# Graph attention over 128 samples: the first eight samples transposed on TensorE, weights requested between loads of x

## The chip, the core and the metric

The kernel runs on one core of a Trainium2 chip. The core has a matrix engine (TensorE, PE in the profile; its weight loads are PEld), a vector engine (VectorE, DVE), a scalar engine (ScalarE, ACT), a general engine (GpSimd, POOL) and a queue engine (SyncE, SP), which here issues every DMA. Each engine works through its own instructions in order and waits on semaphores that others raise. The metric is the device time of one launch in microseconds.

## The reference

128 samples of 128 rows and 384 features go through one attention layer with six heads of 64. `adj` is a mask of 128 x 128 for each sample. The inputs are float32; the biases are not zero.

```python
h = relu(layernorm(x))                       # over the 384 features, eps 1e-5
q, k, v = heads(h @ Wq + bq), heads(h @ Wk + bk), heads(h @ Wv + bv)
scores = einsum('bhqd,bhkd->bhqk', q, k) / 8 + where(adj, 0, -9e15)
ctx = einsum('bhqk,bhkd->bhqd', softmax(scores), v)
out = x + ctx @ Wf + bf
```

## The kernel before

The kernel walks over the samples in steps `s`, one for each sample, from `START` = -12 to the end; steps before 4 and at the end are written out, the rest is a loop of eight steps. Every engine has its own `step` function, and within it the order in which the calls stand is the order in which that engine works: there is no scheduler. Leads and lags (`LEAD_M` = 12 for row moments, `LEAD_N` = 11 for norms, `LEAD_B` = 10 and `LEAD_S` = 8 for the turn, `LAG_C` = 3 for the context) say which sample each call serves in step `s`.

A sample goes this way. SP loads x into a ring of four slots (`load_x`, lines 275 to 279; a slot is asked for again once the norm of four samples earlier is done). VectorE takes row moments (`row_moments`, 631), GpSimd makes two factors of them (`norm_factors`, 396), ScalarE applies them with the relu (`layer_norm`, 463). This gives `h_rows`, with rows on partitions. The projections need h with features on partitions, `hT`, and each of its values as a sum of two parts, `hT_hi` and `hT_lo`, since a product is made of three passes of matmuls (hi x hi, hi x lo, lo x hi; line 538).

The turn from `h_rows` to `hT` goes in pairs of samples by DMA: VectorE transposes 32 x 32 blocks (`turn_h_blocks`, 680), four DMAs write them to memory in another order (`turn_h_out`, 308), one brings them back (`turn_h_in`, 320), ScalarE copies them to `hT_hi` (`hT_to_hi`, 481), and GpSimd subtracts to get `hT_lo` (`hT_to_lo`, 426). There is one landing buffer for it.

Q and K are projected for groups of four samples, 512 columns at a time, in six tiles (`project_qk`, 583; two PSUM banks in turn). Each tile is drained by ScalarE (`drain_qk`, 488) and by VectorE (`qk_to_lo`, 688) into high and low parts. V (`project_v`, 572) and the scores (`scores`, 542) follow for each sample. Keys are padded: `k_parts` holds two heads side by side with zeros in the other's rows, for two groups. These zeros are made once by `zero_k` (240): group 0 at the very start, group 1 in step -5, each half by VectorE and half by ScalarE.

Then VectorE masks the scores and takes the maximum (`mask_and_max`, 645), ScalarE takes exponentials (`exps`, 472), VectorE inverts their sums (`invert_sums`, 666), GpSimd multiplies (`normalise`, 433), VectorE transposes blocks (`turn_blocks`, 672), DMAs turn them by way of memory (`turn_out`, `turn_in`), and TensorE makes contexts (`context`, 559) two samples at a time, in odd steps from step 3 on. `project_out` and `residual` finish a sample.

The weights are loaded by SP (`load_w`, 297): Wq and Wk in step -11, Wv in -9, Wf in -7, each split into high and low parts by ScalarE (line 519) and VectorE (line 725) in fixed steps (`SPLIT_HI_AT`, `SPLIT_LO_AT`). Raw weights lie in the space of `shared`, which later holds V, the probabilities and their blocks; so the trace names all of these `shared`.

Of the kernel before, what the change touches and what calls it, by code (L numbers as in the profile page):

```python
# [11 lines left out]
P = 128  # L12
RING = 8
GROUP = 4
# [13 lines left out]
def bass_preln_graph_attention(nc, x, adj, Wq, bq, Wk, bk, Wv, bv, Wf, bf, out):  # L28
# [23 lines left out]
    SPLIT_HI_AT = (START + 4, START + 4, START + 5, START + 6)  # L52
    SPLIT_LO_AT = (START + 5, START + 5, START + 6, START + 7)
    ZERO_AT = START + 7
    END = B + LAG_C

    with ExitStack() as ctx:
# [86 lines left out]
        hT_loaded = sem("hT_loaded")  # L144
        hT_hi_ready = sem("hT_hi_ready")
# [4 lines left out]
        k_zeroed = sem("k_zeroed")  # L150
# [89 lines left out]
        def zero_k(eng, group, e):  # L240

            to = k_zeros(group, e)
            ones_and_zeros = ident[k_rows(e), None, :].broadcast_to([D, to.shape[1], P])
            if e == 0:
                eng.tensor_scalar(to, ones_and_zeros, 0.0, None, ALU.mult).then_inc(k_zeroed, 1)
            else:
                eng.activation(to, ones_and_zeros, ACT.Copy, scale=0.0).then_inc(k_zeroed, 1)
# [20 lines left out]
        def _(sp):  # L268
# [39 lines left out]
            def turn_h_out(it, s):  # L308

                if not inside(it, s):  # L310
                    return
                read, made = [held(sp, v) for v in (pairs(it, s, 16), count(it, s, plus=1))]
# [7 lines left out]
            def turn_h_in(it, s):  # L320

                if not inside(it, s):
                    return
                split, out_there = [held(sp, v) for v in (pairs(it, s), pairs(it, s, 16 * Q, 16 * Q))]
# [31 lines left out]
            def step(it, s):  # L356
# [31 lines left out]
        def _(pool):  # L388
# [36 lines left out]

            def hT_to_lo(it, s):
                if not inside(it, s):
                    return
                wait(pool, hT_hi_ready, pairs(it, s, plus=1))
# [13 lines left out]
            def step(it, s):  # L443
                if isinstance(it, int) and s + LEAD_M < GROUP:
                    norm_factors(it, s + LEAD_M)
                add_bf(it, s - LAG_F)
                make_mask(it, s + 2)
                normalise(it, s)
                if not isinstance(it, int) or s + LEAD_M >= GROUP:
                    norm_factors(it, s + LEAD_M)  # L450
# [6 lines left out]
        def _(act):  # L457
# [3 lines left out]
            zero_k(act, 0, 1)  # L461
# [19 lines left out]
            def hT_to_hi(it, s):  # L481
                if not inside(it, s):
                    return
# [298 lines left out]
```

## Time and profile before

| what | us |
|---|---|
| median of 3 runs | 1124.05 (1123.31 to 1124.96) |
| the profiled execution, its own time | 1122.84 |
| its span, first to last instruction | 1121.0 |
| TensorE busy in the span | 1062.1 (95%) |
| VectorE busy | 865.4 (77%) |
| ScalarE busy | 698.3 (62%) |
| GpSimd busy | 649.7 (58%) |

The mean granted clock of TensorE is 0.991. The span is what instructions cover; the launch around it makes the difference of 1.8 us to the execution's own time. Times in rows are from the start of the span. A busy share is a mean over a start, a long loop and a tail, so stages have to be looked at apart.

### The profile page before, as it was taken

Reading aid. Unit: us, or ns where it says so; the run is one execution under the profiler, and the core shown is the slowest. Engines: PE = TensorE matmul, PEld = TensorE weight load, DVE = VectorE, ACT = ScalarE, POOL = GpSimd, SP = SyncE. Lnnn points to the kernel's source line nnn. Section 1 sums busy time; section 2 is a strip of 40 time slices with the busy share of each in tenths; the row PEclk is TensorE's granted clock in tenths of the full one; section 3 lists DMA queues with packets and bytes.
Section 4 is the critical chain, followed back from the end, with each engine's and each line's share of the span. In section 5 each row is a group of like instructions: output and inputs, shape, how many; then the busy total and the mean of one; then the engine's idle time right before and its main releaser. Section 6 shows DMA issues by size and latency. Waiting matters only on the chain.

```text
span 1121.0 us, 27666 instructions
## 1 busy us (share of the span) xinstructions
PE 1062.1 (95%) x6720; PEld 955.7 (85%) x6720; DVE 865.4 (77%) x2982; ACT 698.3 (62%) x2152; POOL 649.7 (58%) x1351
## 2 busy tenths in 40 slices
PE   0789999999999999999999999999999999999986
PEld 0568899899989989998998999999898999989975
DVE  5667878788787888878788787878878788887663
ACT  4555766666666666666666666666666666676541
POOL 3336566665656666575566656656566665655442
PEclk9899999999999999999999999999999999999998
DMA  7447777777877777787787787778778777867554
GB/s 220 108 116 212 214 214 224 212 230 212 223 215 211 225 211 227 217 220 215 207 222 219 218 230 206 225 207 225 215 219 233 196 231 211 223 206 212 142 160 136
DMA packets 200859, 231.74 MB, mean 207 GB/s; under 512 B 22912, under 2 KB 176256, under 8 KB 200832
## 3 DMA queue, kind: packets, MB, share of 16 engines
q1 hardware_dynamic: 200832, 231.43, 72.7%
q8 instruction: 10, 0.16, 0.1%
q14 instruction: 17, 0.14, 0.0%
HBM read 130.68 MB, written 100.66 MB: 206 GB/s over the span
## 4 chain that ended last, share of the span: by engine, by line
PE 86%; DMA 5%; DVE 3%; POOL 2%; SPq 1%; issue 1%; ACT 1%; DVEq 0%; POOLq 0%; ACTq 0%
PE ps_qk L538 33%; PE ps_v L538 18%; PE ps_out L538 16%; PE ps_sc L555 11%; PE ps_ctx L567 8%; DMA turned<-shared 2%; DMA shared<-turned 2%; POOL shared L439 1%; SPq L341 1%; DMA shared<-in_L_gnn_Wf_dram 1%; DVE shared L677 1%; DMA h_turned<-h_blocks 0%; ACT shared L477 0%; DVE shared L653 0%; POOL hT_lo L430 0%
## 5 line engine op out<-in xcount | busy, mean ns | idle before, releaser
L477 ACT ACTIVATE shared<-shared,neg_max 128x128 f32<-128x128 f32 x768 | 298.2, 390 | 290.0 <-DVE neg_max L653 290.0
L439 POOL TENSOR_SCALAR shared<-shared,inv_sum 128x128 f32<-128x128 f32 x768 | 269.5, 372 | 263.3 <-DVE inv_sum L670 263.3
L538 PE MATMUL ps_qk<-hT_hi,w_hi 128*128 128x512 f32 x576 | 231.2, 401 | 37.1 <-POOL hT_lo L430 35.4
L677 DVE STREAM_TRANSPOSE shared<-shared 128x768 f32<-128x768 f32 x128 | 125.3, 979 | 149.6 <-POOL shared L439 149.5
L538 PE MATMUL ps_qk<-hT_lo,w_hi 128*128 128x512 f32 x576 | 229.0, 398 | 0.0
L538 PE MATMUL ps_qk<-hT_hi,w_lo 128*128 128x512 f32 x576 | 228.0, 396 | 0.0
L653 DVE CUSTOM_DVE_ANT_0 shared<-ps_sc,mask 128x128 f32<-128x128 f32 x768 | 171.6, 286 | 3.5 <-issue 1.4
L496 ACT ACTIVATE k_parts<-ps_qk,bias_qk 64x512 fp32r<-64x512 f32 x192 | 131.2, 683 | 68.1 <-PE ps_qk L538 65.7
L538 PEld LDWEIGHTS ps_qk<-hT_hi,w_hi 128*128 128x128 f32 x576 | 109.2, 190 | 58.8 <-issue 31.1
L555 PE MATMUL ps_sc<-k_parts,q_parts 128*128 128x256 f32 x1152 | 157.3, 281 | 0.7 <-DVE neg_max L653 0.7
L694 DVE SCALAR_TENSOR_TENSOR k_parts<-ps_qk,bias_qk,k_parts 64x512 fp32r<-64x512 f32 x192 | 141.6, 737 | 16.3 <-ACT k_parts L496 14.6
L555 PEld LDWEIGHTS ps_sc<-k_parts,q_parts 128*128 128x128 f32 x1152 | 152.1, 188 | 1.2 <-DVE neg_max L653 1.1
L477 ACT ACTIVATION_READ_ACCUMULATOR shared<-shared,neg_max 128x1 f32 x768 | 143.6, 187 | 0.0
L538 PE MATMUL ps_v<-w_hi,hT_hi 128*128 128x384 f32 x384 | 137.3, 358 | 2.4 <-DVE shared L705 2.4
L538 PE MATMUL ps_out<-w_hi,cT_hi 128*128 128x384 f32 x384 | 130.6, 340 | 8.0 <-DVE cT_lo L662 5.6
L538 PEld LDWEIGHTS ps_qk<-hT_lo,w_hi 128*128 128x128 f32 x576 | 109.3, 190 | 27.7
L424 POOL TENSOR_TENSOR x_res<-x_res,bf_rows 128x384 f32<-128x384 f32 x128 | 129.1, 1008 | 5.2 <-DMA x_res<-in_x_dram 3.1
L538 PE MATMUL ps_v<-w_lo,hT_hi 128*128 128x384 f32 x384 | 130.4, 339 | 0.0
L538 PE MATMUL ps_v<-w_hi,hT_lo 128*128 128x384 f32 x384 | 130.3, 339 | 0.0
L538 PE MATMUL ps_out<-w_lo,cT_hi 128*128 128x384 f32 x384 | 130.0, 338 | 0.0
L538 PE MATMUL ps_out<-w_hi,cT_lo 128*128 128x384 f32 x384 | 129.9, 338 | 0.0
L538 PEld LDWEIGHTS ps_qk<-hT_hi,w_lo 128*128 128x128 f32 x576 | 109.3, 190 | 20.8
(39 smaller groups left out, 1713.6 us busy)
## 6 DMA issues: line engine op xcount, KB each, us to landing
turned<-shared SPq DMA_DIRECT2D x512, 96.0 KB, 2.7
shared<-turned SPq DMA_DIRECT2D x128, 384.0 KB, 3.5
x_in<-in_x_dram SPq DMA_DIRECT2D x128, 192.0 KB, 3.5
h_turned<-h_blocks SPq DMA_DIRECT2D x256, 96.0 KB, 2.0
hT_in<-h_turned SPq DMA_DIRECT2D x64, 384.0 KB, 5.1
x_res<-in_x_dram SPq DMA_DIRECT2D x128, 192.0 KB, 3.7
out_dram<-out_rows SPq DMA_DIRECT2D x128, 192.0 KB, 3.5
adj_in<-in_adj_dram SPq DMA_DIRECT2D x32, 64.0 KB, 3.1
```

The costliest lines, as they stand in the source:

```text
L341: sp.dma_start(turned[r, :, :, i, :].rearrange("j a n -> a j n"), blocks[i * W:(i + 1) * W, :].rearrange("a (j n) -> a j n", j=Q)).then_in ...
L424: pool.tensor_tensor(x_res[:, s % X_RING, :], x_res[:, s % X_RING, :], bf_rows[:], ALU.add).then_inc(x_bf_ready, 1)
L439: last = pool.tensor_scalar(probs[:, s % 2, h, :], probs[:, s % 2, h, :], inv_sum[:, h:h + 1], 1.0, ALU.mult, ALU.mult)
L477: last = act.activation(probs[:, s % 2, h, :], probs[:, s % 2, h, :], ACT.Exp, bias=neg_max[:, h:h + 1], scale=-1.0, accum_out=row_sum[:, ...
L496: act.activation(to, tile_bank(t)[rows, :].rearrange("p (j n) -> p j n", j=GROUP), ACT.Identity, bias=bias_qk[rows, kind * C + c:kind * C ...
L538: last = pe.matmul(o, lhsT, rhs, start=(n == 0), stop=(n == 3 * C - 1))
L555: last = pe.matmul(o, q_parts[:, a, c, g % 2, j:j + P], k_parts[:, g % 2, b, c, s % GROUP, :, :], start=(n == 0), stop=(n == 2))
L567: last = pe.matmul(ps_ctx[s % 2][o:o + D, (h // 2) * P:(h // 2 + 1) * P], v_rows[:, s % V_RING, h * D:(h + 1) * D], pT[:, s % 2, :, h, :], ...
L653: dve.tensor_tensor_reduce(probs[:, s % 2, h, :], head_scores(h), mask[:, s % 2, :], -ROOT, 3.0e38, ALU.add, ALU.min, neg_max[:, h:h + 1]) ...
L677: dve.transpose(blocks.rearrange("p (j h n) -> p h j n", j=Q, h=NH), probs[:, s % 2, :, :].rearrange("p h (j n) -> p h j n", j=Q)).then_in ...
L694: last = dve.scalar_tensor_tensor(to, tile_bank(t)[rows, :].rearrange("p (j n) -> p j n", j=GROUP), bias_qk[rows, kind * C + c:kind * C + ...
```

## The change

Samples 0 to 7 no longer go through memory to be turned. TensorE transposes their `h_rows`, 128 columns at a time against the identity `ident`, into the two PSUM banks that later hold contexts (`transpose_h`); ScalarE copies from there to `hT_hi` (`hT_first_to_hi`) and VectorE subtracts to get `hT_lo` (`hT_first_to_lo`), one sample at a time. GpSimd raises `hT_split` for them (`pass_on`). Samples from 8 on take the old way.

The weights are requested one at a time, in steps -11, -9, -7 and -5, with loads of x between them. The splits of weights stand at other places of the start (`split_w`). GpSimd makes the zeros of group 1, in two instructions with a wait for the first in between, after the norm factors of sample 7 (`zero_k_late`); group 0 stays with VectorE and ScalarE. Up to step 0, TensorE does V and scores ahead of the Q and K tiles of a step, and VectorE inverts sums and masks ahead of the tiles' low parts. The steps from 1 on keep their order on all engines.

```diff
+    BY_PE_FIRST = 2 * GROUP
+    EARLY = -GROUP - 1
...
             def turn_h_out(it, s):
 
-                if not inside(it, s):
+                if not inside(it, s) or s < BY_PE_FIRST:
                     return
...
                 if isinstance(it, int) and s == START + 1:
                     load_w(W_Q)
-                    load_w(W_K)
...
                 if isinstance(it, int) and s == START + 3:
-                    load_w(W_V)
+                    load_w(W_K)
...
+                    load_w(W_V)
+                if isinstance(it, int) and s == START + 7:
                     load_w(W_F)
...
+            def zero_k_late(e):
+
+                to = k_zeros(1, e)
+                pool.tensor_scalar(to, some_values(e, to.shape[1]), 0.0, None, ALU.mult).then_inc(k_zeroed[1], 1)
+                pool.wait_ge(k_zeroed[1], e + 1)
+
+            def pass_on(s):
+
+                pool.wait_ge(hT_first, s + 2)
+                pool.sem_inc(hT_split)
...
+            def hT_first_to_hi(s):
+
+                act.wait_ge(hT_ready, s + 1)
+                act.activation(hT_hi[:, :, s, :], ps_ctx[s % 2][:, 0:H].rearrange("p (c n) -> p c n", c=C),
+                               ACT.Copy).then_inc(hT_first_hi, 1)
...
+            def transpose_h(s):
+
+                wait(pe, hT_first, s - 1)
+                pe.wait_ge(h_ready, s + 1)
+                for c in range(C):
+                    last = pe.transpose(ps_ctx[s % 2][:, c * P:(c + 1) * P], h_rows[:, s % 2, c * P:(c + 1) * P], ident[:])
+                last.then_inc(hT_ready, 1)
...
+            def hT_first_to_lo(s):
+
+                dve.wait_ge(hT_first_hi, s + 1)
+                dve.tensor_tensor(hT_lo[:, :, s, :], ps_ctx[s % 2][:, 0:H].rearrange("p (c n) -> p c n", c=C),
+                                  hT_hi[:, :, s, :].bitcast(F32), ALU.subtract).then_inc(hT_first, 1)
...
+            def early(s):
+
+                row_moments(0, s + LEAD_M)
+                if START + 3 <= s < EARLY:
+                    if s == EARLY - 2:
+                        split_w(W_Q)
+                    hT_first_to_lo(s + 9)
+                if s == EARLY:
+                    split_w(W_K)
+                    hT_first_to_lo(GROUP)
+                    hT_first_to_lo(GROUP + 1)
+                    qk_to_lo(0, s, slice(0, 2))
+                    hT_first_to_lo(GROUP + 2)
+                    hT_first_to_lo(GROUP + 3)
+
+            def before_first(s):
+
+                row_moments(0, s + LEAD_M)
+                turn_h_blocks(0, s + LEAD_B)
+                drain_v(0, s + LEAD_V)
+                invert_sums(0, s)
+                mask_and_max(0, s + 1)
+                qk_to_lo(0, s, slice(0, 1))
+                turn_blocks(0, s)
+                qk_to_lo(0, s, slice(1, 2))
+                if s == EARLY + 1:
+                    split_w(W_V)
+                if s == EARLY + 3:
+                    split_w(W_F)
```

On VectorE, the first instructions of the kernel before, from the moments of sample 2 to the first two low parts of weights (`h_blocks` are the 32 x 32 blocks on their way to memory, `h_turned_out` counts the DMAs that wrote them):

```order
L638 BN_STATS bn<-x_in 128x6 [waits x_loaded2]
L641 BN_AGGR mean_var<-bn 128x2 [waits bn_done]
L643 TENSOR_SCALAR var_eps<-mean_var 128x1 [waits moments]
L685 STREAM_TRANSPOSE h_blocks<-h_rows 128x3x4x32 [waits h_ready]
L638 BN_STATS bn<-x_in 128x6 [waits x_loaded3]
L641 BN_AGGR mean_var<-bn 128x2 [waits bn_done]
L643 TENSOR_SCALAR var_eps<-mean_var 128x1 [waits moments]
L685 STREAM_TRANSPOSE h_blocks<-h_rows 128x3x4x32 [waits h_ready]
L685 STREAM_TRANSPOSE h_blocks<-h_rows 128x3x4x32 [waits h_ready,h_turned_out]
```

And in the changed kernel, from the moments of sample 6 to the low part of tile 0 (`hT_first_hi` is raised by ScalarE for each sample):

```order
L712 BN_STATS bn<-x_in 128x6 [waits x_loaded2,norm_ready]
L715 BN_AGGR mean_var<-bn 128x2 [waits bn_done]
L717 TENSOR_SCALAR var_eps<-mean_var 128x1 [waits moments]
L763 TENSOR_TENSOR hT_lo<-ps_ctx,hT_hi 128x3x128 [waits hT_first_hi]
L712 BN_STATS bn<-x_in 128x6 [waits x_loaded3,norm_ready]
L715 BN_AGGR mean_var<-bn 128x2 [waits bn_done]
L717 TENSOR_SCALAR var_eps<-mean_var 128x1 [waits moments]
L757 TENSOR_TENSOR w_lo<-shared,w_hi 128x1152 [waits w_hi_ready]
L763 TENSOR_TENSOR hT_lo<-ps_ctx,hT_hi 128x3x128 [waits hT_first_hi] x2
L780 SCALAR_TENSOR_TENSOR q_parts<-ps_qk,bias_qk,q_parts 128x512 [waits qk_hi_ready]
```

The block transposes and their waits for DMAs are gone from VectorE's start; low parts of hT, which wait for ScalarE and for the moments ahead of them in line, stand in their place.

On GpSimd, the changed kernel from the norm factors of sample 7 to those of sample 9 (`k_parts<-ident` are the zeros):

```order
L405 TENSOR_TENSOR rstd<-var_eps,minus_half 128x1 [waits var_ready,h_ready]
L408 TENSOR_SCALAR shift<-mean_var,rstd 128x1 [waits rstd_done]
L431 TENSOR_SCALAR k_parts<-ident 64x24x128 [waits norm_ready]
L431 TENSOR_SCALAR k_parts<-ident 64x24x128 [waits k_zeroed1]
L405 TENSOR_TENSOR rstd<-var_eps,minus_half 128x1 [waits k_zeroed1,hT_first,var_ready,h_ready]
L408 TENSOR_SCALAR shift<-mean_var,rstd 128x1 [waits rstd_done]
```

In the kernel before, GpSimd has `hT_lo` of a pair at places between such factors, and no zeros; now the factors of sample 8 stand behind both zeros and behind a wait for the low parts of all eight samples.

On SP, the piece of the difference at the start (`shared<-in_L_gnn_W..` are the weights):

```order
-L298 DMA shared<-in_L_gnn_Wq_dram 128x3x384
-L298 DMA shared<-in_L_gnn_Wk_dram 128x3x384
+L268 UNCONDITIONAL_BRANCH
+L280 DMA x_in<-in_x_dram 128x384 x4
+L299 DMA shared<-in_L_gnn_Wq_dram 128x3x384
 L368 DMA bias_qk<-in_L_gnn_bq_dram 128x3x1
 L369 DMA bias_qk<-in_L_gnn_bk_dram 128x3x1
-L279 DMA x_in<-in_x_dram 128x384
-L317 DMA h_turned<-h_blocks 32x4x192 x4
-L279 DMA x_in<-in_x_dram 128x384
-L298 DMA shared<-in_L_gnn_Wv_dram 128x3x384
-L328 DMA hT_in<-h_turned 128x768
```

Wk no longer stands ahead of samples 4 and 5, and the four issues of a turn no longer stand between two loads of x.

## Rows read from the trace of the kernel before

**Rows 1.** Stages: length, busy us (instructions) of PE, PEld, DVE, ACT, POOL, clock, DMA share, GB/s.

```profile
0.00:10.00 10.00, 0.00 (x0) 0.00 (x0) 6.01 (x15) 7.32 (x8) 3.91 (x15) 1.00 0.77 226
90.00:200.00 110.00, 110.00 (x692) 99.50 (x691) 88.48 (x307) 70.93 (x220) 67.16 (x143) 1.00 0.75 214
```

**Rows 2.** Waits of TensorE over the span: us in total, times, longest.

```profile
PE ps_qk L538 <- POOL hT_lo L430: 35.4, 2, 31.1
```

**Rows 3.** TensorE's timeline: start, us, engine, line, operation, count, idle before.

```profile
57.61 1.23 PE L555 MATMUL ps_sc<-k_parts,q_parts 128*128 128x256 f32 x9
...
86.20 0.88 PE L567 MATMUL ps_ctx<-shared 128*64 128x128 f32 x12 [2.94 <-DMA shared<-turned]
```

**Rows 4.** The chain that ended last, in order of time: start, us, what.

```profile
9.67 2.91 DMA h_turned<-h_blocks
...
19.54 7.26 DMA shared<-in_L_gnn_Wf_dram
...
31.15 6.61 PE ps_qk L538 x18
...
51.74 4.21 PE ps_qk L538 x9
...
78.94 3.85 DMA turned<-shared
...
106.74 2.10 PE ps_qk L538 x9
```

**Rows 5.** DMA issues from 6 to 7 us: KB each, us to landing.

```profile
x_in<-in_x_dram SPq DMA_DIRECT2D x1, 192.0 KB, 5.2
```

**Rows 6.** VectorE's timeline, columns as in rows 3.

```profile
1.51 1.75 DVE L245 TENSOR_SCALAR k_parts<-ident 64x3072 fp32r<-64x3072 f32 x1 [1.51 <-POOL ident L392]
...
4.17 0.55 DVE L638 BATCH_NORM_STATS2 bn<-x_in 128x6 f32<-128x384 f32 x1
...
5.15 0.55 DVE L638 BATCH_NORM_STATS2 bn<-x_in 128x6 f32<-128x384 f32 x1
...
14.56 2.58 DVE L725 TENSOR_TENSOR w_lo<-shared,w_hi 128x1152 fp32r<-128x1152 f32 x2
...
29.30 3.36 DVE L245 TENSOR_SCALAR k_parts<-ident 64x3072 fp32r<-64x3072 f32 x1
...
38.50 1.51 DVE L694 SCALAR_TENSOR_TENSOR k_parts<-ps_qk,bias_qk,k_parts 64x512 fp32r<-64x512 f32 x2
...
67.40 0.18 DVE L670 RECIPROCAL inv_sum<-row_sum 128x6 f32<-128x6 f32 x1
```

**Rows 7.** GpSimd's timeline.

```profile
5.19 0.27 POOL L406 TENSOR_SCALAR shift<-mean_var,rstd 128x1 f32<-128x1 f32 x1 [0.22 <-POOL rstd L403]
...
15.04 2.15 POOL L406 TENSOR_SCALAR shift<-mean_var,rstd 128x1 f32<-128x1 f32 x1 [0.21 <-POOL rstd L403]
...
28.80 2.24 POOL L430 TENSOR_TENSOR hT_lo<-hT_in,hT_hi 128x768 fp32r<-128x768 f32 x1 [5.22 <-ACT hT_hi L486]
```

**Rows 8.** GpSimd's groups by form: count, busy us, mean ns, idle before.

```profile
L439 POOL TENSOR_SCALAR shared<-shared,inv_sum 128x128 f32<-128x128 f32 x768 | 269.5, 372 | 263.3 <-DVE inv_sum L670 263.3
...
L430 POOL TENSOR_TENSOR hT_lo<-hT_in,hT_hi 128x768 fp32r<-128x768 f32 x64 | 117.6, 1838 | 8.8 <-ACT hT_hi L486 8.8
L403 POOL TENSOR_TENSOR rstd<-var_eps,minus_half 128x1 f32<-128x1 f32 x128 | 70.4, 550 | 22.4 <-DVE var_eps L643 22.4
```

**Rows 9.** ScalarE's timeline.

```profile
5.55 0.71 ACT L469 ACTIVATE h_rows<-x_in,shift,rstd 128x384 f32<-128x384 f32 x1 [0.55 <-POOL shift L406]
...
9.66 2.30 ACT L519 ACTIVATE w_hi<-shared 128x1152 fp32r<-128x1152 f32 x2
...
37.78 1.39 ACT L496 ACTIVATE k_parts<-ps_qk,bias_qk 64x512 fp32r<-64x512 f32 x2 [1.67 <-PE ps_qk L538]
...
61.32 0.39 ACT L477 ACTIVATE shared<-shared,neg_max 128x128 f32<-128x128 f32 x1
```

**Rows 10.** VectorE's reader of the context banks: min/median/max ns.

```profile
L662 DVE TENSOR_TENSOR cT_lo<-ps_ctx,cT_hi x128: 514/546/558, 90.8 to 1114.3; 128x384 fp32r<-128x384 f32 x128
```

More of the change, by code:

```diff
@@ L149, in bass_preln_graph_attention @@
         qk_drained = sem("qk_drained")
-        k_zeroed = sem("k_zeroed")
+        k_zeroed = [sem(f"k_zeroed{i}") for i in range(2)]
         v_ready = sem("v_ready")
@@ L238, in k_zeros, with some_values, late_pairs @@
             return k_parts[k_rows(e), group % 2, :, :, :, 1 - e, :].rearrange("p a c j n -> p (a c j) n")
[L240 to L247, printed above, removed]
+        def some_values(e, times):
+            return ident[k_rows(e), None, :].broadcast_to([D, times, P])
+        def late_pairs(it, s, per=1, plus=0):
+            return pairs(it, s, per, plus - BY_PE_FIRST // 2 * per)
         def tile_parts(it, s, t, part):
@@ L308, in turn_h_out @@
             def turn_h_out(it, s):
-                if not inside(it, s):
+                if not inside(it, s) or s < BY_PE_FIRST:
                     return
-                read, made = [held(sp, v) for v in (pairs(it, s, 16), count(it, s, plus=1))]
+                read, made = [held(sp, v) for v in (late_pairs(it, s, 16), count(it, s, plus=1 - BY_PE_FIRST))]
                 wait(sp, hT_loaded, read)
@@ L320, in turn_h_in @@
             def turn_h_in(it, s):
-                if not inside(it, s):
+                if not inside(it, s) or s < BY_PE_FIRST:
                     return
-                split, out_there = [held(sp, v) for v in (pairs(it, s), pairs(it, s, 16 * Q, 16 * Q))]
+                split, out_there = [held(sp, v) for v in (pairs(it, s), late_pairs(it, s, 16 * Q, 16 * Q))]
                 wait(sp, hT_split, split)
@@ L443, in step @@
             def step(it, s):
-                if isinstance(it, int) and s + LEAD_M < GROUP:
+                if s < 0:
                     norm_factors(it, s + LEAD_M)
+                    make_mask(it, s + 2)
+                    if s == EARLY:
+                        pool.wait_ge(norm_ready, BY_PE_FIRST)
+                        zero_k_late(0)
+                        zero_k_late(1)
+                        for first in range(0, BY_PE_FIRST, 2):
+                            pass_on(first)
+                    return
                 add_bf(it, s - LAG_F)
@@ L465, in layer_norm @@
                     return
-                wait(act, h_blocks_ready, count(it, s, plus=-1))
+                if s < BY_PE_FIRST + 2:
+                    wait(act, hT_ready, s - 1)
+                else:
+                    wait(act, h_blocks_ready, count(it, s, plus=-1 - BY_PE_FIRST))
                 wait(act, x_loaded[s % X_RING], lap(it, s, X_RING) * 16)
@@ L628, in _ @@
             dve.wait_ge(consts_ready, 2)
-            zero_k(dve, 0, 0)
+            zeros = k_zeros(0, 0)
+            dve.tensor_scalar(zeros, some_values(0, zeros.shape[1]), 0.0, None, ALU.mult).then_inc(k_zeroed[0], 1)
             def row_moments(it, s):
```

116 lines of the change are left out of this document (71 added, 45 removed).

## The prediction

> **What bounds the kernel now.** I read four views, from coarse to fine. The stages first: between 90 and 200 us TensorE is busy for 110 of 110 us [rows 1], so from there on the span is TensorE work laid end to end, and what an edit ahead of it saves comes off the end one for one. The waits of TensorE next: nearly all of its waiting is for hT_lo, 35.4 us in two waits, 31.1 of them ahead of its first matmul [rows 2]. Then the marks on its timeline: first scores (sample 0) at 57.61, and contexts of sample 1 at 86.20, after which it no longer waits [rows 3]; the first projection is at 31.15 [rows 4]. That last instant is my **marker**: before it TensorE has done the same projections, scores and contexts in both kernels (plus the transposes in the new one), so span after = 1121.0 minus the shift of the marker, as long as the loop and the tail, which the diff leaves alone, stay as they are. Last the chain: ahead of 31.15 it runs through the way out to memory and back (2.91 us for the first pair's way out) and the load of Wf (7.26 us at 19.54), which ScalarE waits for in line ahead of the second pair [rows 4]. The question is thus one of a start-up schedule: when does the marker come?
>
> **Prices.** Row moments of one sample take VectorE 0.98 us (4.17 to 5.15), a w_lo 1.29 (two in 2.58), the two halves of a K tile's low part 1.51 [rows 6]; the two factors of a norm take GpSimd 0.55 [rows 8] and 0.27 [rows 7], with handoffs 1.0; ScalarE takes 0.71 for a norm, 1.15 for a w_hi, 1.39 for a K tile, 0.39 for one of six exponentials [rows 9]. The new hT_lo reads a bank of 384 columns as cT_lo does, 0.55 [rows 10], and the new hT_hi copies one, for which I take 0.5 of the 0.71 of a norm. A tile of nine matmuls takes TensorE 4.2 us after an idle stretch and 2.10 when running [rows 4]: half speed, so the lower of its two clock levels, 1.2 GHz, and then 2.4.
>
> **Loads.** In the first 10 us the queue moves 226 GB/s [rows 1], and x of sample 4, issued at 6.29, lands 5.2 us later, at 11.5, behind Wk [rows 5]. With Wk (590 kB, 2.6 us at that rate) behind it, it lands at 8.9. Sample 5 then lands at 9.7, Wk at 12.3, sample 6 at 13.1, sample 7 at 14.0, bv and bf by 15.7, Wv at 18.3, Wf at about 23.
>
> **Up to the first projection.** Samples 0 to 3 keep their norms (at 5.55 and each us on). VectorE then goes: moments of 4 (8.9 to 9.9), hT_lo 1, moments of 5 (to 11.4), w_lo of Wq (to 12.75), hT_lo 2, moments of 6 (13.2 to 14.2, as x lands), hT_lo 3 (to 14.75). Only then may TensorE transpose sample 5 and start tile 0: at **15.2** instead of 31.15. For these eight samples 20 DMA issues on SP, eight h_blocks turns, four hT_hi and four hT_lo go; 24 transposes, eight hT_hi and eight shorter hT_lo come, the latter on VectorE instead of GpSimd.
> What the trace does not show is the transpose. Twelve context matmuls of 128 columns take 0.88 us [rows 3], so a sample's three cost 0.2 to 0.9 us at full clock, and twice that at half; I take 0.8 with the latency, the middle, since most run ahead of any projection and so cold. Only samples 5, 6 and 7 lie on the path; the upper end costs 3 us more.
>
> **From there to the first scores.** Tile 0 runs cold to 19.1, then the transposes of 6 and 7, tile 1 from 19.9 to 22.1, tile 2 to 24.2. From here tile t+2 needs the bank of tile t, so the chain goes tile, ScalarE, VectorE, tile. ScalarE does w_hi of Wv ahead of tile 1 (to 22.1), tile 1 to 23.8, tile 2 to 25.2, the norm of sample 8 and w_hi of Wf to 27.05, tile 3 to 28.5, tile 4 to 30.6, tile 5 to 32.9; the last low part is done at 33.7. V of sample 0 is projected meanwhile, and scores come at **33.8** instead of 57.61: 23.8 us earlier. In before, scores also stood behind the first tile of the next group and so behind its pairs; now they stand ahead of it.
>
> **From the scores to the marker.** Before, 28.6 us (57.61 to 86.20). The exponentials of sample 0 ended at 61.5 [rows 9], but the inverse of its sums came at 67.40, since VectorE had two tiles' low parts ahead of it [rows 6]; the change puts it, and the next mask, ahead of the tiles. In the new order I get: mask 0 to 38.2, exponentials to 40.4, inverse 41.3, normalised 43.5 (six at 0.372 [rows 8]), blocks of sample 0 turned by 45.2, of sample 1 by 51.75. From its blocks to context, sample 1 took 0.33 + 1.0 us of issue and 3.85 + 3.4 us of transfers (78.94 to 86.20 [rows 3, 4]); I take 2.9 for the 3.85, what the first turn of h took (2.91 at 9.67 [rows 4]). Marker at **59.5**, 25.7 us after the scores.
>
> **GpSimd's zeros.** The second half of the padded keys moves from VectorE (1.75 us, or 3.36 when it had to wait) and ScalarE to GpSimd: two instructions of 3072 elements, which start when norm 7 is done, at 18.1. No row has this instruction. A tensor_scalar of the same engine takes 0.27 us for 1 column [rows 7] and 0.372 for 128 [rows 8], so 0.84 ns a column: 2.8 us each, both done at 23.9. The upper bounds are four hT_lo of 768 columns, 7.35, or 24 of the 128-column ones, 8.9 [rows 8]. I take 2.8, because it is the only row of one source, and the slope leaves the fixed cost out. At 2.8 it is covered: the norm of sample 8, next in GpSimd's line, is ready at 24.9, and ScalarE reaches it at 25.2. The cover is 0.3 us thin; each us more per instruction then costs 2 us, for ScalarE has tiles 3 to 5 behind that norm.
> Two engines were also in each other's way here: a shift of GpSimd took 2.15 us instead of 0.27 and ended with VectorE's two w_lo [rows 6, 7], and VectorE's zeroing of 29.30 took 3.36 instead of 1.75 while GpSimd's hT_lo ran to 31.04 [rows 6, 7]. In my schedule w_lo of Wk runs from 15.7 to 17.0, ahead of the zeros (and holds norm 7 up, which is counted), and that of Wv at 25.95, behind them.
> The Trainium skill, page "SBUF — State Buffer", section "Who interferes with whom", calls this an exclusive lock between GpSimd and a VectorE instruction with two SBUF inputs, held for a whole instruction by whoever issues first. The rows agree (2.15 and 3.36 us). By that rule, if w_hi of Wk came after norm 7, w_lo of Wk would stand behind the first zeros and the sum would be 1099.
> As a schedule that is: w_lo of Wk ends at 19.5 instead of 17.0, hT_lo 4 and 5 at 20.6, where tile 0's low part was due at 20.15; with the transposes of 6 and 7 behind it some 1 us, which lies in the range.
>
> **Sum.** Marker 86.20 - 59.5 = 26.7 us. I set handoffs at 0.05 us where chains of this trace show up to 0.15 at some, over about 15 on the path, and take 0.7 off: **26.0**. Against the profiled execution, 1122.84 (span 1121.0), that gives 1096.8; the median of the runs, 1124.05, lies 1.2 above it, so **1098.0**. Work taken out of the loop: none.
>
> **Rivals.**
> (a) The zeros cost GpSimd 6.6 to 8.9 us each, the rate of hT_lo or of the 128-column instructions one by one. They end at 31.5 to 36, w_lo of Wv (in GpSimd's way as above) and the norm of sample 8 wait for them, and tile 3 is drained 7 to 12 us later. Time 1105 to 1110. For it: only rows with two sources or short columns are direct. Against: the slope of one-source instructions.
> The Trainium skill, page "GPSIMD Engine Reference", section "Elementwise — side-by-side cycle accounting", has GpSimd at about 2.6 cycles an element and lays this to two inputs, against 1.03 where the port alone binds. By the first the zeros would be some 6.7 us each (3072 at 1.2 GHz; an estimate), which is this rival; by the second 2.6, which is the forecast.
> The hT_lo rows (768 in 1.84 us, two sources) agree with the first figure, and the slope of 0.84 ns with the second.
> (b) The start is earlier but the attention of the first samples binds: less of the 16 us at the first projection passes on, as SP asks for x only when a norm has freed a slot and Wv, Wf stand behind such requests. With x and weights each 2 to 5 us later than I have them, 1102 to 1107. Against: TensorE waits for drains, not loads, in my schedule from 19 us on.
> (c) Slower than before: TensorE's clock stays at 1.2 GHz through the start-up, since the new order breaks its work into tiles with gaps. From tile 0 to the marker TensorE has 12 tiles, four V and four scores, 36 us at full clock; doubled, and with the drains no longer hidden, that is up to 33 us more than my schedule against 26 us gained: 1131. It decides only if the lower level lasts past about 50 us. Against: my gaps are 0.5 to 1 us, 3 us only at the marker, and in before the first two tiles took 6.61 us together [rows 4], so the second was already at the upper level for most of its length.
> (d) The turn by TensorE is in place, but TensorE was not what the start waited for, and the marker stays within 2 us: 1124. Against: the 31.1 us wait [rows 2].
>
> **Chances.** Forecast (1093 to 1102) 0.68; (a) 0.14; (b) 0.10; quicker than 1093, with loads and clock both kinder, 0.03; (d) 0.02; (c) 0.03. The low end of the range is 26 plus the terms I may have set too high: 1.9 of cold clock, 1.5 on the loads, 0.9 on the transfer, so 1093; the high end takes in (b) and half of (a): 1107. A measurement of this kernel can tell 0.2%, 2.2 us, from no change; faster by more than that 0.95, within it 0.02, slower 0.03.
>
> **What would show it.** First projection near 15, first scores near 34, marker near 59 to 60; GpSimd's two zeros at 2.8 us each, done before 25; the norm of sample 8 on ScalarE not waiting for GpSimd; no waits of TensorE between 90 and 1000. Zeros of over 3 us, a transpose of over 1 us, x of sample 6 after 14 us, or a clock of 1.2 GHz past 25 us would each prove a step wrong.

## The result and the profile after

The changed kernel takes **1107.3 us** (median of 4 runs, 1106.61 to 1108.22), against 1123.68 for the kernel before beside it (1123.24 to 1124.96): a ratio of 0.9853, 95% interval 0.9836 to 0.987. It is faster by 16.4 us, not by the 26 forecast. The time lies 5.3 us above the forecast's 1093 to 1102, and 0.3 above 1107, the high end that the prediction gives when it takes in a part of its rivals. The profiled execution took 1108.22 us, its span is 1106.4.

The stages of after (from, to, length, then as in rows 1):

```profile
0.00:16.00 16.00, 5.29 (x19) 3.35 (x20) 11.73 (x30) 12.17 (x16) 7.35 (x21) 1.00 0.79 234
16.00:40.00 24.00, 12.40 (x52) 9.35 (x50) 10.47 (x19) 10.24 (x16) 19.48 (x8) 0.82 0.21 71
...
200.00:600.00 400.00, 399.93 (x2578) 362.18 (x2577) 325.49 (x1137) 262.02 (x819) 248.29 (x515) 1.00 0.77 218
```

From 200 us on the loop is TensorE work laid end to end, as in [rows 1]. Between 16 and 40 us, TensorE is busy for only 12.40 of 24 us, and the one engine that works nearly all the time is GpSimd (19.48). The waits of TensorE, where [rows 2] had 35.4 us for hT_lo:

```profile
PE ps_qk L591 <- DVE k_parts L780: 12.5, 3, 11.5
PE ps_ctx L631 <- ACT h_rows L493: 6.8, 2, 6.5
```

The long wait of before is gone; a new one of 11.5 us stands in the middle of the start. Its cause is found by going from engine to engine. GpSimd's timeline, from the factors of sample 7 to those of sample 8:

```profile
16.24 1.52 POOL L405 TENSOR_TENSOR rstd<-var_eps,minus_half 128x1 f32<-128x1 f32 x1 [0.43 <-DVE var_eps L717]
17.97 0.26 POOL L408 TENSOR_SCALAR shift<-mean_var,rstd 128x1 f32<-128x1 f32 x1 [0.21 <-POOL rstd L405]
18.32 16.19 POOL L431 TENSOR_SCALAR k_parts<-ident 64x3072 fp32r<-64x3072 f32 x2
35.08 0.56 POOL L405 TENSOR_TENSOR rstd<-var_eps,minus_half 128x1 f32<-128x1 f32 x1 [0.56 <-POOL k_parts L431]
```

The two zeros take 16.19 us, not 5.6. Behind them in line are the factors of sample 8, and ScalarE waits for these:

```profile
36.23 0.71 ACT L493 ACTIVATE h_rows<-x_in,shift,rstd 128x384 f32<-128x384 f32 x1 [11.58 <-POOL shift L408]
36.84 1.15 ACT L508 ACTIVATE w_hi<-shared 128x1152 fp32r<-128x1152 f32 x1
37.90 2.79 ACT L531 ACTIVATE k_parts<-ps_qk,bias_qk 64x512 fp32r<-64x512 f32 x4
```

ScalarE stands still for 11.58 us at the norm of sample 8. The copies of two finished K tiles out of PSUM stand behind it, and so TensorE has no free bank (its timeline):

```profile
15.71 0.78 PE L591 MATMUL ps_qk<-hT_hi,w_hi 128*128 128x512 f32 x1
...
40.17 0.79 PE L591 MATMUL ps_qk<-hT_hi,w_hi 128*128 128x512 f32 x1 [11.54 <-DVE k_parts L780]
...
46.18 1.23 PE L609 MATMUL ps_sc<-k_parts,q_parts 128*128 128x256 f32 x9
...
71.61 0.88 PE L621 MATMUL ps_ctx<-shared 128*64 128x128 f32 x12 [1.86 <-DMA shared<-turned]
```

So the first projection came at 15.71 (31.15 before), the first scores at 46.18 (57.61), and the contexts of sample 1, the marker, at 71.61 (86.20 [rows 3]). The chain that ended last (start, us, what) shows the same:

```profile
18.32 7.98 POOL k_parts L431
26.38 8.15 POOL k_parts L431
40.17 4.21 PE ps_qk L591 x9
```

Both zeros lie on it, and behind them a tile at half speed (4.21 instead of the 2.10 of [rows 4]): after the 11.54 us of idling TensorE starts at the lower level, 1.2 GHz (the granted clock is 0.50 from 40.2 to 44.3 us).

### The profile page after: what moved, and what is told of

Same layout as the page of the kernel before. It is cut to its first block, busy times and chain, and to the rows that moved or that the text cites. A ratio compares the mean times of both kernels' runs of the same rounds, so it can differ in the third digit from the quotient of the medians.

```text
span 1106.4 us, 27730 instructions
## 1 busy us (share of the span) xinstructions
PE 1065.8 (96%) x6744; PEld 958.3 (87%) x6744; DVE 862.4 (78%) x2981; ACT 695.1 (63%) x2155; POOL 658.4 (60%) x1349
## 4 chain that ended last, share of the span: by engine, by line
PE 89%; POOL 3%; DVE 3%; DMA 2%; issue 1%; ACT 1%; SPq 1%; DVEq 0%; POOLq 0%; ACTq 0%
PE ps_qk L591 34%; PE ps_v L591 18%; PE ps_out L591 17%; PE ps_sc L609 12%; PE ps_ctx L621 8%; POOL k_parts L431 1%; DMA shared<-turned 1%; POOL shared L452 1%; DMA turned<-shared 1%; ACT shared L501 0%; SPq L342 0%; DMA x_in<-in_x_dram 0%; DVE bn L712 0%; POOL rstd L405 0%; DVE shared L727 0%
## 5 line engine op out<-in xcount | busy, mean ns | idle before, releaser
L591 PE MATMUL ps_qk<-hT_hi,w_hi 128*128 128x512 f32 x576 | 230.5, 400 | 12.5 <-DVE k_parts L780 12.5
```

The costliest lines, as they stand in the source:

```text
L591: last = pe.matmul(o, lhsT, rhs, start=(n == 0), stop=(n == 3 * C - 1))
```

## The experiments

The theory: GpSimd's zeros, and they alone, took what is missing. The rivals: something else in the schedule is late as well (loads, transposes, clock), or the zeros are long only because another engine is in their way. The marks in this table are from each kernel's TensorE timeline; the times are medians, with the ratio to the kernel before on the same chip. The marks come from one execution each and carry about 1 us of chance: tile 0 starts at the lower clock level and took 2.99 us in z_memset and 3.98 in z_twoop, as the level rose sooner or later in it.

| kernel | us | ratio (95%) | first projection | first scores | marker |
|---|---|---|---|---|---|
| before | 1123.7 to 1124.6 | 1 | 31.15 | 57.61 | 86.20 |
| after | 1107.3 | 0.9853 (0.9836 to 0.987) | 15.71 | 46.18 | 71.61 |
| z_memset | 1095.6 | 0.9742 (0.972 to 0.9764) | 15.41 | 33.15 | 59.33 |
| z_twoop | 1095.4 | 0.9736 (0.9711 to 0.9761) | 15.50 | 34.41 | 60.40 |
| z_vector | 1097.0 | 0.9743 (0.9723 to 0.9763) | 15.46 | 34.38 | 60.20 |
| z_half | 1099.7 | 0.9772 (0.9753 to 0.9791) | 15.52 | 38.80 | 64.87 |
| w_old | 1097.1 | 0.9753 (0.9723 to 0.9783) | 17.09 | 35.19 | 61.01 |
| o_old | 1101.1 | 0.9796 (0.977 to 0.9821) | 15.80 | 36.65 | 64.61 |
| t_alone | 1102.7 | 0.9801 (0.9766 to 0.9836) | 16.73 | 38.63 | 66.29 |
| b_pool | 1128.0 | 1.0028 (1.0011 to 1.0046) | 30.37 | 59.75 | 88.11 |

**What the zeros cost by themselves (forms).** The changed kernel, with twelve more GpSimd instructions behind all other work, each waiting for the one before.

```diff
+            def times(to, of):
+                form(pool.tensor_scalar(to, of, 0.0, None, ALU.mult))
...
+            times(to, some_values(0, to.shape[1]))
...
+            times(flat[h, 0:3072], src[h, 0:3072])
+            times(F32_flat[h, 0:3072], src[h, 0:3072])
+            times(F32_flat[:, 0:3072], src[:, 0:3072])
+            for n in (1536, 768, 384, 128, 2):
+                times(F32_flat[h, 0:n], src[h, 0:n])
+            form(pool.memset(F32_flat[h, 0:3072], 0.0))
+            form(pool.tensor_tensor(F32_flat[h, 0:3072], src[h, 0:3072], src[h, 0:3072], ALU.mult))
```

> The changed kernel, with twelve GpSimd instructions behind its last work, each waiting for the one ahead, while VectorE has next to nothing to do; its time is some 60 us longer and tells nothing. In the changed kernel one zeros instruction took 8.05 us, 2.62 ns a column. Theory (the rate is GpSimd's own for one source): the same instruction again 8 us, one with a contiguous source, a contiguous float32 target or 128 partitions also 7.5 to 8.5, and 1536, 768, 384 and 128 columns in proportion (4.1, 2.1, 1.1, 0.4). Rival 1 (VectorE was in its way): all forms near 2.8 us here. Rival 2 (the repeated source row or the broken target): the first 8, those with a contiguous source and target near 2.8. Rival 3 (the write as float32r): those to a float32 target near 2.8.

GpSimd's groups by form (columns as in rows 8):

```profile
L493 POOL TENSOR_SCALAR k_parts<-ident 64x3072 fp32r<-64x3072 f32 x2 | 15.9, 7944 | 11.6 <-PE ps_out L621 11.5
L493 POOL TENSOR_SCALAR shared<-w_hi 64x3072 f32<-64x3072 f32 x1 | 7.9, 7940 | 0.1
L504 POOL TENSOR_TENSOR shared<-w_hi 64x3072 f32<-64x3072 f32 x1 | 5.3, 5299 | 0.1
L503 POOL MEMSET shared<- 64x3072 f32 x1 | 2.7, 2651 | 0.1
L493 POOL TENSOR_SCALAR shared<-w_hi 64x128 f32<-64x128 f32 x1 | 0.5, 521 | 0.1
L493 POOL TENSOR_SCALAR shared<-w_hi 64x2 f32<-64x2 f32 x1 | 0.2, 218 | 0.1
```

With all other engines done, the instruction takes as long as in the start-up: 7944 ns. It is not the broadcast source, nor the type of the target (7940 with neither), and not a fixed cost: (7940 - 218) / 3070 is 2.52 ns a column, three times the 0.84 of the prediction. A memset of the same size takes 2651 ns. So the price belongs to the instruction, and the rival of another engine in the way falls; in the start-up the two took 8.16 us on average, 0.2 more. (The tensor_tensor row, 5299 ns, reads the same columns as both of its inputs.) What does not fit yet is that 128 columns take 521 ns here, and 372 in the kernel's own `normalise` [rows 8], which is a tensor_scalar too.

**Which part of the form decides (forms2).** The same place, other arguments.

```diff
+                form(pool.tensor_scalar(a, b, 0.0, None, ALU.mult))
+                form(pool.tensor_scalar(a, b, 0.0, 1.0, ALU.mult, ALU.mult))
+                form(pool.tensor_scalar(a, b, 0.0, 0.0, ALU.mult, ALU.add))
+                form(pool.tensor_scalar(a, b, 0.0, None, ALU.add))
+                form(pool.tensor_scalar(a, b, inv_sum[h, 0:1], None, ALU.mult))
+                form(pool.tensor_scalar(a, b, inv_sum[h, 0:1], 1.0, ALU.mult, ALU.mult))
+            form(pool.tensor_scalar(to, some_values(0, to.shape[1]), 0.0, 1.0, ALU.mult, ALU.mult))
```

> The changed kernel with thirteen GpSimd instructions behind its last work: multiplication by an immediate alone, with a second operation (times 1, plus 0), addition alone, and multiplication by a column of scalars with and without a second operation, each over 3072 and over 128 columns, and the zeros with a second operation. In the run before, one operation with an immediate cost 2.53 ns a column (0.521 us for 128), while the two-operation rows of the kernel (0.372 for 128 columns, 0.265 for one) give 0.84. Theory (the second operation decides): all two-operation forms 2.6 to 3.0 us for 3072, all others 8 us. Rival 1 (scalars from a column decide): the two with a column near 2.8, the others 8. Rival 2 (the slope of the kernel's rows was no rate at all, as spans on GpSimd are rough): all 8 us.

GpSimd's groups by form; lines 498 to 503 are the first six lines of the diff in order, each run over 3072 and over 128 columns, and 504 is the last, the kernel's own zeros with a second operation:

```profile
L501 POOL TENSOR_SCALAR shared<-w_hi 64x3072 f32<-64x3072 f32 x1 | 8.0, 7952 | 0.1
L498 POOL TENSOR_SCALAR shared<-w_hi 64x3072 f32<-64x3072 f32 x1 | 8.0, 7951 | 10.1 <-PE ps_out L621 10.1
L502 POOL TENSOR_SCALAR shared<-w_hi,inv_sum 64x3072 f32<-64x3072 f32 x1 | 8.0, 8022 | 0.1
...
L500 POOL TENSOR_SCALAR shared<-w_hi 64x3072 f32<-64x3072 f32 x1 | 2.7, 2747 | 0.1
L499 POOL TENSOR_SCALAR shared<-w_hi 64x3072 f32<-64x3072 f32 x1 | 2.7, 2746 | 0.1
L503 POOL TENSOR_SCALAR shared<-w_hi,inv_sum 64x3072 f32<-64x3072 f32 x1 | 2.8, 2822 | 0.1
L504 POOL TENSOR_SCALAR k_parts<-ident 64x3072 fp32r<-64x3072 f32 x1 | 2.7, 2746 | 0.1
...
L498 POOL TENSOR_SCALAR shared<-w_hi 64x128 f32<-64x128 f32 x1 | 0.5, 523 | 0.1
L499 POOL TENSOR_SCALAR shared<-w_hi 64x128 f32<-64x128 f32 x1 | 0.3, 292 | 0.1
```

That settles it: with one operation 7.95 to 8.02 us, with two 2.75 to 2.82, in multiplication and addition alike and whether the factor is a constant or a column. The form that does more is three times as quick; why, no run shows. From 292 to 2746 ns the two-operation form costs (2746 - 292) / 2944 = 0.83 ns a column, the slope of the prediction. All three tensor_scalars of GpSimd in the kernel before (mask, shift, `normalise`) have two operations; the zeros are the first with one.

**The zeros mended (z_memset, z_twoop).** Each changes one line of the changed kernel.

```diff
-                pool.tensor_scalar(to, some_values(e, to.shape[1]), 0.0, None, ALU.mult).then_inc(k_zeroed[1], 1)
+                pool.memset(to.bitcast(F32), 0.0).then_inc(k_zeroed[1], 1)
```

> The changed kernel with the two zeros as memsets on GpSimd, which have no source; nothing else. A memset of 128 columns took 0.205 us against 0.098 for one, so 0.84 ns a column by that slope: 2.7 us each, done by 24, and the norm of sample 8 starts near 25 instead of 36.2. Theory (the zeros are the whole miss): scores of sample 0 near 34, contexts of sample 1 near 60, time 1095 to 1097. Rival (behind the zeros the first samples' attention binds): scores near 34, but contexts no earlier than 66 and time 1102 or more. If memsets have no better rate than the zeros (8 us), 1107.

```diff
-                pool.tensor_scalar(to, some_values(e, to.shape[1]), 0.0, None, ALU.mult).then_inc(k_zeroed[1], 1)
+                pool.tensor_scalar(to, some_values(e, to.shape[1]), 0.0, 1.0, ALU.mult, ALU.mult).then_inc(k_zeroed[1], 1)
```

> The changed kernel with a second operation (times 1) in the two zeros instructions, nothing else. Theory (second operation decides): 2.8 us each, done by 24, scores of sample 0 near 33.5, contexts of sample 1 near 59.5, time 1094 to 1097, as with memsets. Rival (same rate): 8 us each, 1107.

From the timelines of z_memset, GpSimd, ScalarE and TensorE:

```profile
18.00 5.38 POOL L431 MEMSET k_parts<- 64x3072 f32 x2
...
25.09 0.71 ACT L493 ACTIVATE h_rows<-x_in,shift,rstd 128x384 f32<-128x384 f32 x1 [0.74 <-POOL shift L408]
...
29.12 0.50 PE L591 MATMUL ps_qk<-hT_hi,w_hi 128*128 128x512 f32 x1 [0.80 <-DVE k_parts L780]
...
33.15 1.30 PE L609 MATMUL ps_sc<-k_parts,q_parts 128*128 128x256 f32 x9
...
59.33 0.88 PE L621 MATMUL ps_ctx<-shared 128*64 128x128 f32 x12 [2.50 <-DMA shared<-turned]
```

And of z_twoop, GpSimd and TensorE:

```profile
18.11 5.60 POOL L431 TENSOR_SCALAR k_parts<-ident 64x3072 fp32r<-64x3072 f32 x2
...
60.40 0.88 PE L621 MATMUL ps_ctx<-shared 128*64 128x128 f32 x12 [2.30 <-DMA shared<-turned]
```

In z_memset the norm of sample 8 waits 0.74 us instead of 11.58 and TensorE's long wait is 0.80 us, and in both kernels all marks fall within a microsecond of where the prediction had them. Both are faster than after, by 11.7 and 11.9 us: 1095.6 and 1095.4 us, which can't be told apart. z_twoop changes the fewest words, a second operation in the same instruction.

**The zeros elsewhere (z_vector, z_half).** In z_vector both instructions stand on VectorE behind the low parts of samples 4 and 5; in z_half one of them does, the other stays on GpSimd in its one-operation form (GpSimd's wait behind it is then for both).

```diff
-                        zero_k_late(0)
-                        zero_k_late(1)
...
+                dve.tensor_scalar(to, some_values(e, to.shape[1]), 0.0, None, ALU.mult).then_inc(k_zeroed[1], 1)
...
                     hT_first_to_lo(GROUP + 1)
+                    zero_k_late(0)
+                    zero_k_late(1)
                     qk_to_lo(0, s, slice(0, 2))
```

> The changed kernel with both zeros on VectorE, behind the low part of hT of sample 5, where VectorE stood idle for 1.55 us; 1.75 us each. Theory: 3.5 us less the idle time puts the low part of tile 0 back by 2 us, of which tile 1 on TensorE hides about one; norm of sample 8 near 26; scores near 35, contexts of sample 1 near 61, time 1096 to 1098. Rival (attention binds): 1102 or more.

```diff
-                        zero_k_late(0)
                         zero_k_late(1)
...
+                dve.tensor_scalar(to, some_values(e, to.shape[1]), 0.0, None, ALU.mult).then_inc(k_zeroed[1], 1)
...
                     hT_first_to_lo(GROUP + 1)
+                    zero_k_late(0)
                     qk_to_lo(0, s, slice(0, 2))
```

> The changed kernel with one half of the zeros on VectorE (1.75 us into 1.55 us of idle time) and the other on GpSimd (8.05 us). Theory (a cover of 5.9 us, then cost one for one): GpSimd is done at 26.4 and norm factors of sample 8 at 27.4, so the norm of sample 8 comes at 27.4 instead of 24.7; 2 to 3 us worse than without any zeros on GpSimd, time 1098 to 1100. Rival (cost in proportion to the zeros, without a cover): half of the way, 1101 to 1102.

From the timelines of z_half, GpSimd, VectorE and TensorE:

```profile
18.13 9.45 POOL L431 TENSOR_SCALAR k_parts<-ident 64x3072 fp32r<-64x3072 f32 x1
...
18.01 1.74 DVE L804 TENSOR_SCALAR k_parts<-ident 64x3072 fp32r<-64x3072 f32 x1
...
33.23 0.74 PE L590 MATMUL ps_qk<-hT_hi,w_hi 128*128 128x512 f32 x1 [3.94 <-DVE k_parts L779]
```

z_vector came out as expected and is as good as the mended kernels; on VectorE the one-operation form takes 1.74 us. In z_half GpSimd is done at 27.6 us, 4.2 later than in z_memset, since its zeros took 9.45 us, not the 8.05 expected; the last tile of the group starts at 33.23, 4.1 later than in z_memset (29.12). In after GpSimd was done 11.1 us later than in z_memset, and that tile started 11.1 later (40.17). Against z_twoop, whose tile 0 was as slow as z_half's (3.98 and 3.99 us), the delays are 3.9 and 2.8 us for z_half, 10.8 and 9.8 for after. So the cover is a threshold of about a microsecond or less, thin as the prediction had it, and what goes beyond it is paid in full. The time, 4.1 us above z_memset's where after lies 11.7 above it, speaks for a threshold too; the marker alone (5.5 of 12.3 us) would fit a loss in proportion nearly as well.

**The other parts (w_old, o_old, t_alone).** w_old is z_memset with the weights requested as before; o_old is z_memset with TensorE's and VectorE's order of before in steps -4 to 0; t_alone has both edits, on top of z_vector, so that of the change only the transposes are left, with the new places of the weights' splits and of the zeros on VectorE.

```diff
                     load_w(W_Q)
+                    load_w(W_K)
...
                 if isinstance(it, int) and s == START + 3:
-                    load_w(W_K)
+                    load_w(W_V)
...
-                    load_w(W_V)
-                if isinstance(it, int) and s == START + 7:
                     load_w(W_F)
```

> The kernel with memsets, with the weights requested as in the kernel before (Wq and Wk together in step -11, Wv in -9, Wf in -7). Theory (loads of x set the start, as the prediction has it): x of sample 4 lands near 11.5 instead of 9.1 and that of sample 6 behind Wv, near 15.5 instead of 13; first projection 2 to 3 us later, near 17.5 to 18, and all marks with it; time 1097 to 1099. Rival (other waits cover it): marks within 0.5 us, 1094 to 1096.5.

VectorE and TensorE in w_old:

```profile
10.76 0.56 DVE L711 BATCH_NORM_STATS2 bn<-x_in 128x6 f32<-128x384 f32 x1 [2.32 <-DMA x_in<-in_x_dram]
...
17.09 0.78 PE L590 MATMUL ps_qk<-hT_hi,w_hi 128*128 128x512 f32 x1
```

The moments of sample 4 wait longer for x again, and start at 10.76; in z_memset they start at 8.88. The first projection and the marker are later by 1.7 us each, a little less than expected. The 1.5 us between the medians is as the theory had it, but lies within their spread (1094.4 to 1098.8 and 1093.1 to 1097.8): the time alone shows no difference.

```diff
+                    project_qk(0, s)
                     project_v(0, s + LEAD_V)
                     scores(0, s + 1)
-                    project_qk(0, s)
...
+                qk_to_lo(0, s, slice(0, 2))
                 drain_v(0, s + LEAD_V)
                 invert_sums(0, s)
-                mask_and_max(0, s + 1)
-                qk_to_lo(0, s, slice(0, 1))
                 turn_blocks(0, s)
-                qk_to_lo(0, s, slice(1, 2))
+                mask_and_max(0, s + 1)
```

> The kernel with memsets, with the order of before in steps -4 to 0: on TensorE the tiles ahead of V and scores, on VectorE the tiles' low parts ahead of V, the inverse and the mask. Theory: scores of sample 0 stand behind one more tile, 2.1 us later, and the stretch from scores to the contexts of sample 1 is 1 to 3 us longer; contexts of sample 1 at 62 to 64.5, time 1097.5 to 1101. Rival (the order does not matter): 59.3 and 1094 to 1096.5.

The first scores are 3.5 us later, the marker 5.3 and the time 5.5, more than expected for the scores (2.1) and just above the ranges for the other two. The first inverse of sums on VectorE, in z_memset and in o_old, shows where more is lost on the way:

```profile
40.13 0.17 DVE L744 RECIPROCAL inv_sum<-row_sum 128x6 f32<-128x6 f32 x1
46.44 0.18 DVE L744 RECIPROCAL inv_sum<-row_sum 128x6 f32<-128x6 f32 x1
```

It comes 9.8 us after the first scores in o_old, and 7.0 after them in z_memset.

> The transposes on TensorE alone: weights requested as before, TensorE's and VectorE's order in steps -4 to 0 as before, no zeros on GpSimd (both halves on VectorE as in z_vector). If the parts add: z_vector's 1097.0 plus the 1.5 to 1.7 of w_old and the 5.5 of o_old, 1104 (1102 to 1106), contexts of sample 1 at 67 (60.2 + 1.7 + 5.3); so the transposes alone are worth about 20 us, the other two 7. Rival: the parts lean on each other, the earlier start is of use only with the new order behind it, as attention of samples 0 and 1 binds from there: over 1108, contexts of sample 1 past 71.

The time is 1102.7 us and the marker 66.29: the parts add nearly, and the rival falls. Walking from before to after, the marker comes 19.9 us earlier by the transposes, with the new places of splits and zeros (86.20 to 66.29), 6.1 earlier by the two orders (to 60.20), and 11.4 later by the zeros' way from VectorE to GpSimd (to 71.61): together 14.6 earlier. Each of these shares carries the microsecond of chance in the marks.

**The zeros in the old start (b_pool).** The kernel before, with the zeros of group 1 on GpSimd in the one-operation form. That also takes them off VectorE and ScalarE, where they took 3.36 [rows 6] and 2.76 us.

```diff
                 if s % 2 == 0:
                     hT_to_lo(it, s + LEAD_S)
+                if isinstance(it, int) and s == ZERO_AT:
+                    for e in range(2):
...
+                        pool.tensor_scalar(to, ones_and_zeros, 0.0, None, ALU.mult).then_inc(k_zeroed_late, 1)
+                        pool.wait_ge(k_zeroed_late, e + 1)
...
-                    if s == ZERO_AT:
-                        zero_k(act, 1, 1)
...
-                    if s == ZERO_AT:
-                        zero_k(dve, 1, 0)
```

> The kernel before with the zeros of group 1 put on GpSimd in the one-operation form, behind the norm factors of sample 7, and nothing else changed. Theory: 16 us from about 34.6 hold back the norm factors and hT_lo behind them on GpSimd (the one of 40.72 comes at about 52), the first K and Q tile of group 1 (51.74) and the contexts of sample 1 (86.20) move by 8 to 11, time 1132 to 1136. Rival: GpSimd idles enough there (it waits 2.75, 3.68 and 1.19 us between its instructions in that stretch) to take them in, and the time stays within 2 us of before: then it is only the new, shorter start that made the zeros cost anything.

TensorE in before, ahead of the first tile of group 1:

```profile
51.74 0.79 PE L538 MATMUL ps_qk<-hT_hi,w_hi 128*128 128x512 f32 x1 [4.29 <-POOL hT_lo L430]
```

GpSimd and TensorE in b_pool:

```profile
31.21 16.00 POOL L458 TENSOR_SCALAR k_parts<-ident 64x3072 fp32r<-64x3072 f32 x2
...
51.34 0.80 PE L543 MATMUL ps_qk<-hT_hi,w_hi 128*128 128x512 f32 x1 [8.01 <-DVE k_parts L700]
55.99 0.50 PE L543 MATMUL ps_qk<-hT_hi,w_hi 128*128 128x512 f32 x1 [0.85 <-POOL hT_lo L431]
59.75 1.23 PE L561 MATMUL ps_sc<-k_parts,q_parts 128*128 128x256 f32 x9
```

Neither expectation was met: slower by 3.1 us (1.2 to 5.2) by the ratio, between the two. The zeros do stop a tile of group 0 for 8.01 us by the same chain as in after. But in the kernel before TensorE waited 4.29 us for hT_lo ahead of the tile at 51.74, and that wait is now 0.85: much of the new wait fills an old one. The relief of the other two engines helps as well: the zeros start at 31.21, not the 34.6 expected, and the first projection comes 0.8 us earlier. The first scores come only 2.1 us later in all, and the marker 1.9; that the time moves by some 1.2 more I can't place, it is within the spread of the runs of before in that comparison (1121 to 1129). The same 16 us thus cost two or three, all told, where the start has slack, and twelve where the rest of the change has taken it out.

## Why the prediction was right or wrong

The forecast failed in one step, the price of **GpSimd's zeros**: 2.8 us each, measured 7.98 and 8.15. That zeros of over 3 us would prove a step wrong was one of its own signs. The slope of 0.84 ns a column was sound in itself (0.83 for that form), but both rows it came from are instructions with two operations, and the zeros have one. "The only row of one source" looked at the number of inputs and passed over the number of operations, and no row of before shows a tensor_scalar of GpSimd with one.

What was built on that price is right. The zeros started at 18.32 (18.1 forecast). "Each us more per instruction then costs 2 us" gives 2 x 5.25 - 0.3 = 10.2 us, with 5.25 for 8.05 less 2.8; the cold tile behind the wait, 4.21 instead of 2.10, adds 2.1, and 59.5 + 12.3 = 71.8, against 71.61 measured. The cold tile was not in the rule.

For the time the same gives 1098.0 + 12.3 = 1110.3, which is 3.0 above what was measured. Of these, 0.9 stand in the profiled execution (1108.22, where the sum gives 1109.1), nearly all of it the 0.7 taken off for handoffs; 2.1 are the luck of the runs, whose median lies 0.9 below the profiled execution in after, where the forecast had it 1.2 above.

**Rival (a)** came about: it named 6.6 to 8.9 us for each of the zeros and 1105 to 1110 for the time, and was given a chance of 0.14. Its reasons are another matter. Two sources are not what makes the zeros long: a tensor_tensor of this size, with the same columns as both inputs, took 5.30 us. That hT_lo's rate (1.84 us for 768 columns, so 7.35 here) comes near is luck, since the zeros have one source. And 24 short instructions of the zeros' form (0.52 us each) would be 12.5 us, not 8. Its w_lo of Wv did not wait for the zeros either (VectorE, after):

```profile
25.36 1.35 DVE L757 TENSOR_TENSOR w_lo<-shared,w_hi 128x1152 fp32r<-128x1152 f32 x1
```

It ran in its usual 1.35 us while GpSimd was zeroing; what waited was the norm of sample 8. The two figures that the Trainium skill gives, page "GPSIMD Engine Reference", section "Elementwise — side-by-side cycle accounting" (2.6 cycles for two inputs, 1.03 at the port), led to estimates of 6.7 and 2.6 us. Measured are 5.30 for two inputs, 2.65 to 2.82 for two operations or a memset, and 7.95 for one operation: the second figure fits two operations and the memset, and neither fits the one.

**The rest of the schedule** held within a microsecond, as the mended kernels show:
- First projection 15.2: 15.41 to 15.71. A sample's transposes, taken at 0.8 us, were 0.87 to 0.90 ahead of tile 0; behind it, those of 6 and 7 together took 0.87 in after.
- First scores 33.8 and marker 59.5 at 2.8 us a zero: 34.41 and 60.40 in z_twoop (2.80 each), 33.15 and 59.33 in z_memset (2.69 each).
- The factors of sample 7, which were said to be held up by w_lo of Wk, took 1.52 us instead of 0.55 (the row at 16.24 above). Here the Trainium skill's rule (page "SBUF — State Buffer", section "Who interferes with whom") agrees; for w_lo of Wv, which it would have had wait for the zeros, it does not. Of the two rows that the prediction set beside the rule, the one of 3.36 us is a VectorE instruction with one input, so only the one of 2.15 us is of the kind it named. Its schedule by the rule has an error too: behind the first zeros (18.1 to 20.9) w_lo of Wk would have ended at 22.2, not 19.5. It ran from 16.01 to 17.36, ahead of them, so nothing hung on that.
- The marker's arithmetic: 86.20 - 71.61 = 14.6, and the span went from 1121.0 to 1106.4, by 14.6 too. That it fits so well is luck, as shown below.
- From first scores to marker after took 25.4 us (25.7 forecast), so rival (b), in which the attention binds, did not come. Nor did rival (c), a clock that stays down: in after, TensorE was at half speed up to the marker only at the very start and after the long wait. Rival (d) falls with 15.71.
- The 1.2 us added because the profiled execution lay below the median was not seen: z_twoop's median, 1095.4, lies 2.6 below the forecast of 1098.0, of which 0.9 stand in its profiled execution (1095.86 against 1096.8), whose marker is later than forecast by 0.9.

In the other profiled executions the shift of the marker and that of the span lie 0.2 to 2.8 us apart, to either side: the marker does not set the span as exactly as the 14.6 suggest. Behind the marker TensorE still waited in after, 0.51 us at 76.88 and 0.67 at 106.00, where the longest such wait of before is 0.3 us up to 1000; the prediction had named "no waits of TensorE between 90 and 1000" as a sign. Against that, the V projection behind the marker ran at the lower clock level in before, but not in after. The chain of before:

```profile
87.07 3.11 PE ps_v L538 x9
```

The stage of after, with a granted clock of 1.00:

```profile
72.00:90.00 18.00, 17.49 (x117) 15.40 (x113) 15.15 (x61) 11.29 (x38) 12.86 (x24) 1.00 0.75 213
```

In it the same nine matmuls of V took 1.69 us from 72.41 on. So what lies behind the marker was not the same work at the same pace, and that it came out equally long in these two executions is chance.

With its second operation the change would have come out inside the forecast's own range, 1093 to 1102.

## What to carry to other kernels

Take the price of a new instruction from rows of the same form, the number of its operations and inputs included; if there are none, its bounds are those of the nearest forms, and the value between them is a guess however good the slope looks. A helper put on an idle engine is priced by what is queued behind it there: name that instruction, when it is due, and who waits for it. The cover was a threshold here, not a share. When a change tightens a schedule, the cover that the old one gave can be gone: in the old start these 16 us cost two or three.

## What the runs showed of the hardware

- GpSimd's tensor_scalar on 3072 columns: 7.95 us with one operation, 2.75 with two; a memset 2.65, a tensor_tensor with the same columns as both inputs 5.30; the one-operation form costs the same on 64 and on 128 partitions in the same run (7940 and 7963 ns).
- Whether VectorE and GpSimd are in each other's way depends on the pair of instructions and their order. VectorE's zeroing, begun 0.1 us ahead of GpSimd's (z_half), made that 9.45 us long instead of 7.95. VectorE's w_lo, begun while GpSimd's zeros ran (after), was not held up (1.35) and lengthened them by at most 0.2 (7.98 and 8.15 on the chain). But VectorE's zeroing, begun while GpSimd's hT_lo ran (before), was held up: 3.36 us instead of 1.75 [rows 6, 7].
- After idling for 3.94 us (z_half), 8.01 (b_pool) and 11.54 (after), TensorE's first matmul of a tile took 0.74, 0.80 and 0.79 us, the lower level; after waits of 0.22 to 0.97 us in these kernels it took 0.47 to 0.51. After the waits of 1.86 to 2.94 us ahead of the marker the level fell in some executions and not in others: the V projection behind it took 3.05 us in z_twoop (wait 2.30) and 1.69 in z_memset (wait 2.50).
